# A graph attention edge loop: row sums and weighing on four steps at once, bias and maxima joined to scores by TensorE, gathers released by half blocks

### What is the reference?

```python
Q = (h @ Wq).reshape(n, H, HD)
K = (h @ Wk).reshape(n, H, HD)
V = (h @ Wv).reshape(n, H, HD)
score = jnp.einsum('ehd,ehd->eh', K[src], Q[dst]) / np.sqrt(HD) + edge_bias
m = jax.ops.segment_max(score, dst, num_segments=n)
ex = jnp.exp(score - m[dst])
denom = jax.ops.segment_sum(ex, dst, num_segments=n)
attn = ex / denom[dst]
out = jax.ops.segment_sum(attn[:, :, None] * V[src], dst, num_segments=n)
return out.reshape(n, DIM) @ Wp + bp
```

### What does the change do?

- Weighing and row sums run on four steps at once instead of two; the buffers of weighed rows and products are laid out for that.
- The factor 1/sqrt(32) is applied to Q in the first stage. The bias is added to the transposed scores on TensorE by a product with a matrix of zeros and ones, and scores, bias and minus the maxima are joined in one accumulation of three products, which the exponential reads from PSUM. VectorE's bias addition and subtraction go.
- The sums of steps 6 and 7 of a block are added to the accumulator by VectorE, like the others; the products with `keep_t` on TensorE and the copies of `put_sums` on ScalarE go.
- The gathered rows are released, and gathered again, by half blocks.
- The Q rows of block b+2 are picked whole in the slot of block b, with one load of registers, and the order of the work in the slots changes. Three blocks are taken out ahead of the loop.
- The bias is stored by rows in the first stage, without its transposes.

```diff
@@ first stage
-                nc.scalar.activation(q_parts[:, 2 * p:2 * p + 2, 0:DIM], q_two[(KV_TILES + p) % 5], ACT.Copy).then_inc(q_hi, 1)
+                nc.scalar.activation(q_parts[:, 2 * p:2 * p + 2, 0:DIM], q_two[(KV_TILES + p) % 5], ACT.Copy,
+                                     scale=SCALE).then_inc(q_hi, 1)
...
@@ edge loop
-        xw = sb("xw", [P, 4, XC], f32)
-        prod = sb("prod", [P, 2, 2, DIM], f32)
+        xw = sb("xw", [P, BLK, XC], f32)
+        prod = sb("prod", [P, HALF, DIM], f32)
...
+        PEEL = RING
+        TURNS = (BLOCKS - 2 - PEEL) // RING
+        TAIL = PEEL + RING * TURNS
...
@@ GpSimd
-                pool.wait_ge(kv_free, b + 1)
-                pool.sem_inc(pool_go, 1)
-                for j in range(BLK):
...
+                for h in range(2):
+                    pool.wait_ge(x_ready, 2 * b + h + 1)
+                    pool.sem_inc(pool_go, 1)
+                    for j in range(HALF * h, HALF * h + HALF):
+                        nc.gpsimd.indirect_dma_start(
+                            out=kv[:, q * BLK + j, :], out_offset=None, in_=dram["kv"],
+                            in_offset=bass.IndirectOffsetOnAxis(ap=idx[:, q, j:j + 1], axis=0)).then_inc(gathered[q], 16)
...
@@ TensorE
-                nc.tensor.transpose(score_t, score[:, q, :], ident[:]).then_inc(score_turned, 1)
...
+                pe.wait_ge(reduced, 2 * b + 2)
+                nc.tensor.matmul(score_t, score[:], ident[:], start=True, stop=False)
+                nc.tensor.matmul(score_t, spread, bias[q], start=False, stop=True).then_inc(score_turned, 1)
...
-                nc.tensor.transpose(max_e, seg_max, ident[0:L, 0:L]).then_inc(max_turned, 1)
...
+                nc.tensor.matmul(diff, ident[:], score[:], start=True, stop=False)
+                nc.tensor.matmul(diff, bias[q], spread, start=False, stop=False)
+                nc.tensor.matmul(diff, seg_max, minus, start=False, stop=True).then_inc(diff_ready, 1)
...
-            def add_sums(b, tile, j):
-
-
-                pe.wait_ge(acc_done, BLK * b + j + 1)
-                nc.tensor.matmul(o_ps[j % 4][:, 0:XC], keep_t[:], t_acc[:, bass.ds(tile[j - BY_PE], 1), :],
-                                 start=False, stop=True).then_inc(summed, 1)
...
+            def slot(b, turn, q, first, more, more2):
                 q1, q2 = (q + 1) % RING, (q + 2) % RING
...
+                n = 4 * b + 6
+                if more2:
+                    hot_rows(t2, q2, 0, n)
+                    ahead = regs(tiles[0:1, q2, :], tiles_in[q2], t2)
                 sums(b, 0, more)
+                if more2:
+                    pick_q(b + 2, q2, 0, ahead[0:2])
+                sums(b, 2, more)
                 if more:
...
+                    turn_score(b + 1, t1, q1)
+                    hot_mod(t1, q1, 0, n + (1 if more2 else 0))
                 if more2:
+                    pick_q(b + 2, q2, 1, ahead[2:4])
                 sums(b, 4, more)
...
                 if more2:
+                    hot_rows(t2, q2, 1, n + 2)
                 sums(b, 6, more)
                 if more:
+                    differences(b + 1, q1)
+                    hot_mod(t1, q1, 1, n + (3 if more2 else 1))
...
+                    pick_q(b + 2, q2, 2, ahead[4:6])
+                    pick_q(b + 2, q2, 3, ahead[6:8])
...
@@ ScalarE
-            def put_sums(b, j, tile):
-
-                act.wait_ge(summed, BLK * b + j + 1 + 4)
-                nc.scalar.activation(t_acc[:, bass.ds(tile[j - BY_PE], 1), :], o_ps[j % 4][:, 0:XC].unsqueeze(1),
-                                     ACT.Copy).then_inc(acc_done, 1)
...
+                if more2:
+                    hot_rows(q2, 0, n)
                 copy_cut(b, 0)
+                if more:
+                    hot_mod(0, n + (1 if more2 else 0))
                 copy_cut(b, 1)
                 copy_cut(b, 2)
+                if more2:
+                    hot_rows(q2, 1, n + 2)
+                copy_cut(b, 3)
                 if more:
...
+                    keep_max(b + 1)
                     exponential(b + 1)
...
+                    hot_mod(1, n + (3 if more2 else 1))
+                for j in range(4, BLK):
+                    copy_cut(b, j)
...
@@ VectorE
-            def subtract_max(b, q):
-                dve.wait_ge(max_turned, b + 1)
-                V.tensor_tensor(diff[:], score[:, q, :], max_e, ALU.subtract).then_inc(diff_ready, 1)
...
+                V.tensor_reduce(score[:, HALF * H * h:HALF * H * (h + 1)],
+                                prod[:].rearrange("p s (h d) -> p (s h) d", d=HD),
                                 axis=AX.X, op=ALU.add).then_inc(reduced, 1)
...
+                def weigh(h):
+
+                    dve.wait_ge(sum_made, BLK * b + HALF * h + HALF)
+                    js = slice(HALF * h, HALF * h + HALF)
+                    V.tensor_tensor(
+                        xw[:, js, :].rearrange("p s (h c) -> p s h c", c=HC),
+                        kv[:, q * BLK + HALF * h:q * BLK + HALF * h + HALF, DIM:KVC].rearrange("p s (h c) -> p s h c", c=HC),
+                        prob[:, HALF * H * h:HALF * H * (h + 1)].rearrange("p (s h) -> p s h", h=H).unsqueeze(3)
+                        .to_broadcast([P, HALF, H, HC]), ALU.mult).then_inc(x_ready, 1)
...
                 dve.wait_ge(prob_ready, b + 1)
                 weigh(0)
                 if more:
...
+                    multiply(b + 1, t1, q1, 2)
+                    multiply(b + 1, t1, q1, 3)
...
                 if more:
+                    reduce(b + 1, 1)
                 accumulate(0)
...
+                weigh(1)
                 accumulate(1)
...
                 accumulate(2)
                 if more:
+                    scan_forward(b + 1, t1, q1)
                 accumulate(3)
...
                 if more:
                     scan_back(b + 1, q1, True)
                 if more2:
...
+                    multiply(b + 2, t2, q2, 0)
+                accumulate(4)
                 if more2:
...
+                    multiply(b + 2, t2, q2, 1)
+                for j in range(5, BLK):
+                    accumulate(j)
+                if more2:
+                    reduce(b + 2, 0)
```

More of the change, by code:

```diff
@@ L25 @@
 EPS = 1e-5
+SCALE = float(1.0 / np.sqrt(HD))
 NT = 125
@@ L32 @@
 BLOCKS = STEPS // BLK
-BY_PE = 6
+HALF = BLK // 2
 RING = 3
@@ L240, in turn_tables @@
             def turn_tables(c):
[L241 to L244, removed]
+                if c >= 2:
+                    pe.wait_ge(tab_copied, c - 1)
+                nc.tensor.transpose(tab_ps[c % 2][:, 0:P], src_f[:, c, :], ident[:]).then_inc(tab_turned, 1)
             def neighbours():
@@ L317, in copy_tables @@
             def copy_tables(c):
-                for n, dst in enumerate((idx_t, bias_t)):
-                    act.wait_ge(tab_turned, 2 * c + n + 1)
-                    nc.scalar.activation(dst[:, c, :], tab_ps[n][:, 0:P], ACT.Copy).then_inc(tab_copied, 1)
+                act.wait_ge(tab_turned, c + 1)
+                nc.scalar.activation(idx_t[:, c, :], tab_ps[c % 2][:, 0:P], ACT.Copy).then_inc(tab_copied, 1)
             act.wait_ge(consts, 7)
@@ L516, in edge_loop @@
         modf = [factors[MOD_AT[n], c:c + BLK * P] for n, c in enumerate((RING * BLK * P, 1320, 1320 + BLK * P))]
-        grid_f = sb("grid_f", [P, P], f32)
+        grid_f = prod[:].rearrange("p s c -> p (s c)")[:, 0:P]
         grid = sb("grid", [P, P], bf16)
         idx = sb("idx", [P, RING, BLK], i32)
-        bias = sb("bias", [P, RING, BLK], f32)
+        bias = [flat[0:BLK, 660 + n * P:660 + (n + 1) * P] for n in range(RING)]
+        spread = flat[0:BLK, 1100:1100 + L]
+        minus = flat[0:L, 1930:1930 + L]
         tiles = sb("tiles", [1, RING, BLK], i32)
-        score = sb("score", [P, RING, L], f32)
-        diff = sb("diff", [P, L], f32)
+        score = sb("score", [P, L], f32)
         prob = sb("prob", [P, L], f32)
@@ L577, in edge_loop, with slots @@
         block = ctx.enter_context(nc.Block())
-        TURNS = BLOCKS // RING
+        PEEL = RING
+        TURNS = (BLOCKS - 2 - PEEL) // RING
+        TAIL = PEEL + RING * TURNS
+        def slots(eng, slot):
+            for b in range(PEEL):
+                slot(b, b // RING, b % RING, b == 0, True, True)
+            with eng.Fori(0, TURNS) as k:
+                for q in range(RING):
+                    slot(RING * k + PEEL + q, k + PEEL // RING, q, False, True, True)
+            for b in range(TAIL, BLOCKS):
+                slot(b, b // RING, b % RING, False, b + 1 < BLOCKS, b + 2 < BLOCKS)
         @block.gpsimd
@@ L621, in load_bias @@
             def load_bias(b, q):
-                sp.dma_start(bias[:, q, :], dram["bias_t"][:, bass.ds(b * BLK, BLK)]).then_inc(bias_in[q], 16)
+                sp.dma_start(bias[q], dram["bias_r"][bass.ds(b * BLK, BLK), :]).then_inc(bias_in[q], 16)
             def load_nq(b, q):
@@ L667, in slot @@
                 store_cut(b, 0)
-                store_cut(b, 1)
+            for b in range(3):
```

(148 more changed lines are left out.)

187 lines of the change are left out of this document (52 added, 135 removed).

### Where does the old version spend its time?

One profiled execution on the slowest core, in us unless ns is written; L12 is line 12 of the kernel. 1 busy time (PEld: TensorE's weight loads), 2 busy tenths in 40 slices (PEclk: granted clock), 3 DMA queues, 4 the chain that ended last, 5 costly groups with the idle time before them and its releaser, 6 DMA issues. The chain is left out here.

```text
span 1986.7 us, 48901 instructions
## 1 busy us (share of the span) xinstructions
PE 1770.8 (89%) x10178; PEld 1222.2 (62%) x10178; DVE 1654.1 (83%) x3685; ACT 1066.8 (54%) x2579; POOL 1129.8 (57%) x1249
## 2 busy tenths in 40 slices
PE   7968999998999999999999999999954799999997
PEld 5854555555555555555555555555532799999997
DVE  5577998988998898898998989888856688888886
ACT  5554555555555555555555555555541455555554
POOL 3045666666666666666666666666612455555553
PEclk9988999999999999999999999999985799999999
DMA  8626676666766766666666666666645111111110
GB/s 264 228 65 166 187 190 182 186 184 177 189 187 176 190 183 177 185 188 188 183 186 183 184 191 179 183 187 183 183 129 159 51 47 46 44 45 46 46 47 24
DMA packets 159388, 299.04 MB, mean 151 GB/s; under 512 B 54809, under 2 KB 91534, under 8 KB 159357
## 3 DMA queue, kind: packets, MB, share of 16 engines
q0 software_dynamic: 71792, 238.49, 43.5%
q1 hardware_dynamic: 84997, 57.92, 10.2%
q10 hardware_dynamic: 2568, 2.25, 0.4%
HBM read 266.96 MB, written 31.62 MB: 150 GB/s over the span
## 5 line engine op out<-in xcount | busy, mean ns | idle before, releaser
L600 POOL DMA_INDIRECT b_kv<-d_kv,b_idx x880 | 847.9, 964 | 466.9 <-issue 254.0
L773 PE MATMUL b_o_ps<-b_xw,b_sum_w 128*128 128x264 f32 x1760 | 513.2, 414 | 25.8 <-ACT b_lanes L886 20.5
L886 ACT ACTIVATE b_lanes<-b_o_ps 32x264 f32<-32x264 f32 x880 | 325.6, 381 | 320.7 <-DVE t_acc L1014 299.7
L726 PE MATMUL b_q_ps<-q_parts,b_pick_t 128*128 x2640 | 401.9, 283 | 54.6 <-issue 37.5
L726 PEld LDWEIGHTS b_q_ps<-q_parts,b_pick_t 128*128 128x128 bf16 x2640 | 256.1, 97 | 242.7 <-issue 168.6
L956 DVE TENSOR_TENSOR b_prod<-b_kv,b_q_ps 128x512 f32<-128x512 f32 x440 | 299.8, 681 | 125.1 <-DMA b_kv<-d_kv,b_idx 87.2
L773 PEld LDWEIGHTS b_o_ps<-b_xw,b_sum_w 128*128 128x128 f32 x1760 | 300.6, 191 | 136.7 <-issue 40.8
L1002 DVE TENSOR_TENSOR b_xw<-b_kv,b_prob 128x528 f32<-128x528 f32 x440 | 310.6, 706 | 1.4 <-PE b_o_ps L782 1.1
L962 DVE TENSOR_REDUCE b_score<-b_prod 128x16 f32<-128x512 f32 x440 | 298.8, 679 | 4.0
L1014 DVE TENSOR_TENSOR t_acc<-t_acc,b_o_ps 128x264 f32 x660 | 275.0, 417 | 9.4 <-DVE t_acc L1014 0.6
L860 ACT ACTIVATE b_pick_t<-b_hot_ps,b_one 128x512 bf16<-128x512 f32 x221 | 151.9, 687 | 135.6 <-PE b_hot_ps L744 113.8
(11 more groups left out here) (213 smaller groups left out, 2077.1 us busy)
## 6 DMA issues: line engine op xcount, KB each, us to landing
b_kv<-d_kv,b_idx POOLq DMA_INDIRECT x880
d_kv<-a_kvst SPq DMA_DIRECT2D x48, 260.0 KB, 3.5
n_t_in<-d_t SPq DMA_DIRECT2D x50, 128.9 KB
n_x_in<-in_x SPq DMA_DIRECT2D x50, 125.0 KB
out<-n_res SPq DMA_DIRECT2D x50, 125.0 KB
d_t<-t_acc SPq DMA_DIRECT2D x1, 5775.0 KB
a_raw<-in_xT SPq DMA_DIRECT2D x9, 640.0 KB, 6.5
b_lanes<-d_nq SPq DMA_DIRECT2D x111, 32.2 KB
```

Of the source, the lines that this page charges most:

```text
L600: nc.gpsimd.indirect_dma_start(out=kv[:, q * BLK + j, :], out_offset=None, in_=dram["kv"], in_offset=bass.IndirectOffsetOnAxis(ap=idx[:, q ...
L726: last = nc.tensor.matmul(q_ps[pair % 2][:, j % 2, :], pick_t[:, q, j * P:(j + 1) * P], q_parts[:, bass.ds(tile[j % 2], 1), part * DIM:(pa ...
L773: last = nc.tensor.matmul(o_ps[j % 4][:, 0:XC], sum_w[:, j * P:(j + 1) * P], xw[:, j % 4, :], start=True, stop=j < BY_PE)
L886: nc.scalar.activation(lanes[96:P, j, :], o_ps[j % 4][96:P, 0:XC], ACT.Copy).then_inc(cut_copied, 1)
```

### What were the times without the change?

| what | value |
|---|---|
| time, median of 3 runs | 1989.78 us (1983.8 to 1992.58) |
| profiled execution: its own time, its span | 1988.4 us, 1986.7 us |
| granted TensorE clock, mean of the span | 0.963 |
| TensorE busy | 1770.8 us (89%) |
| VectorE busy | 1654.1 us (83%) |
| ScalarE busy | 1066.8 us (54%) |
| GpSimd busy | 1129.8 us (57%) |
| bias added to the scores (L970), one | 217 ns |
| maxima subtracted (L992), one | 218 ns |

### What was predicted before the run?

VectorE sets the edge loop's pace, busy 10.50 of 11.86 us per block, TensorE almost as full; mostly from waits, 0.7 us saved per block times 110 is 77 us, giving 1912 us, range 1855 to 1980 us (8 in 10).

### Faster or slower?

The edit saved 3.3% of the run time.

| | before | after |
|---|---|---|
| time, median | 1989.3 us | 1924.13 us (1921.11 to 1925.93) |
| ratio to before, 95% interval | | 0.9674 (0.9648 to 0.9699) |
| span of the profiled execution | 1986.7 us | 1919.4 us |
| distance of two blocks in the edge loop, mean | 11.94 us | 11.43 us |
| first backward scan of the loop | 158.3 us | 147.8 us |

A forecast was written before the change was run, and what follows sets the result against it.

The forecast's parts named there:

- The step on waits: Edge loop: the gain must come from waits, VectorE's 0.72 us per block for gathered rows and 14.2 us in all for TensorE.
- new waits: Edge loop: the exponential behind the eighth sum and three TensorE products, ScalarE's later copies behind the exponential; no separate size.
- The step on VectorE's work: VectorE in the edge loop: work hardly changes, 0 to 0.2 us saved per block.
- four joined instructions: VectorE: four weighings into two and four row sums into two, about 0.13 us fixed each, save about 0.5 us per block.
- two dropped ones: VectorE: dropping the bias addition and the subtraction, about 0.22 us each, saves 0.4 us per block.
- two more additions: VectorE: the two additions that move there, 417 ns each, give back 0.83 us per block.
- the products for bias and maxima: TensorE: sheds 1.4 us per block and takes back three small products, about 0.8 us.
- The way to the other side: Edge loop: chain of TensorE, exponential and copies becomes the bound, 12.2 us per block, about 2027 us; slower given 0.14.

### Why was the prediction right, and where its sum was off?

The forecast was 1912 us in a range of 1855 to 1980 us, with 77 us saved, all of it in waits of the edge loop; 1924 us and 65 us were measured.

**The main cause.** Gathering by half blocks took VectorE's wait for gathered K and V rows out of the loop. Before, GpSimd could gather a block again only when all eight steps were weighed, and the first product of a block, which needs all eight gathers, waited 42.3 us in 59 blocks for rows; after, it waits for none. With this part alone in the kernel before, 1987.87 us became 1952.2 us. With this part undone in the changed kernel, 1924 us became 1996.74 us, slower than before. So the release by halves is necessary for all of the gain, and brings 36 of the 65 us by itself. Part of what it does the prediction did not see: eight times in the loop GpSimd pauses about 2 us between two gathers, before and after. Before, each pause was followed by a wait for rows and a block of 12.5 to 14.8 us, together some 17 us above the median block of 11.82 us; after, no wait and no long block follows.

**The step on waits: right in cause, and larger than forecast.** The prediction said that the gain must come from waits: that for rows goes, and new waits eat part of it, which left 0.7 us a block. VectorE's waits for other engines and transfers were 67.0 us in 59 blocks, 1.1 us a block, and after the change none is left. With the release by halves as the only change some 0.5 us a block went to another wait, for the maxima that stand in TensorE's queue. In the whole change that wait is gone too, and VectorE's own instructions fill the block. This is read from the traces; no run adds the remaining parts one by one. Together, on top of the halves, they take the time from the first to the last backward scan from 1265.6 to 1245.6 us, and the first scan from 157.2 to 147.8 us.

**The step on VectorE's work: mis-sized.** The prediction counted 0.5 us a block for four joined instructions, 0.4 us for two dropped ones and 0.83 us for two more additions, a saving of 0 to 0.2 us. VectorE's busy time rose by 0.23 us a block. With its waits for its own additions, its own part of a block rose by 0.6 us, from about 10.8 to 11.4 us. Two terms were off:

- The additions, most of all. One was priced at its duration, 0.42 us. Between other instructions it costs 0.34 us, so the six before held VectorE for about 2.1 us a block. After, three stand in a row, each waiting for the one before, at 0.57 us each (712.58 to 714.29 us in the changed kernel's trace), and two more stand in a pair (0.91 us); the eight hold it for 3.6 us. The two that moved thus cost 1.5 us, not 0.83 us. With VectorE busy for 94.4% of the loop and waiting only for itself, this lies on the path.
- A joined instruction was credited with 0.13 us, the fixed part of the profiled duration. A weighing of 0.70 us is followed 0.62 us after its start by the next instruction, so part of the duration is overlapped already, and what a join saves is read from the distance of two starts: 0.06 to 0.07 us, 0.26 us for the four, half of what was credited. The Trainium skill says so, on its page "Perfetto Trace Analysis" under "Optimizing Scalar/DVE Operations": the engine's overhead per instruction is about half of what the profiled duration shows, because the acknowledgement of the write overlaps with the next instruction. The trace agrees: by the 60 ns that this page of the Trainium skill gives for VectorE on SBUF, four joins would save an estimated 0.24 us. With weighing and row sums split again, a block at the full clock grew by only 0.12 us, since the additions then wait less for each other.

The two dropped instructions gave the 0.4 us (0.29 and 0.13 us between starts). On TensorE's side the products for bias and maxima were put at 0.8 us; from 500 to 1200 us they are busy 126.1 us in 61.5 blocks where the two transposes before took 33.6 us in 59, which is 1.5 us more a block.

Together the loop saved 0.51 us a block where 0.7 us was forecast: 55 instead of 77 us. The sum came that near because two errors offset each other, waits that gave more and additions that cost more than reckoned, and that is luck.

**A term that the sum lacked: the start.** The first backward scan came at 147.8 instead of 158.3 us, so 10.5 us were saved ahead of the loop. VectorE enters the edge loop 4.6 us earlier (its first fill of the tables starts at 125.2 instead of 129.8 us), and between the first block's products it no longer stands 5.61 us waiting for picked Q rows. These 10.5 us, too, brought the total nearer to the forecast without having been forecast.

**The way to the other side: the wrong danger.** The prediction feared the chain of the eighth sum, ScalarE's copy and the exponential, at 12.2 us a block and 2027 us. The chain is there (the eighth sum waits 0.54 us for the copy of the fourth) but ends before VectorE needs it: in one block the exponential ends at 703.12 us, and VectorE, at a row sum since 702.91 us, begins to weigh at 704.05 us. The danger was TensorE's clock, which the prediction did not mention. Moving the two additions to VectorE, with nothing else, made the kernel before 178 us slower (2166.32 us): TensorE stood idle 1.83 us ahead of the sums, the granted clock behind the gap was 0.50, and its mean over the loop 0.76. Gathering by halves as well did not help (2168.31 us). Giving TensorE two products with zeros in that gap brought the clock back to 0.99 and the time to 2007.64 us. The Trainium skill's page "TensorE: Matmul & The Clock Gate", under "What's actually happening", states that the clock follows how busy the engine has lately been, with two levels; the traces agree, with 0.50 and 1.00 as the clock of short stretches. The changed kernel has the same two additions on VectorE but keeps 0.99, and part of that is due to the joined operations: with them split, the mean clock in the loop was 0.95, 34 of 109 distances between the scans of neighbouring blocks rose above 12.3 us, nearly all of them right after a stretch at the lower clock, and the kernel took 1962.63 us. Which of the other parts (the products that TensorE gained, the new order) holds the rest of the clock was not taken apart.

### What carries over to other kernels?

When a ring of buffers is released whole, follow one round from release to rows landed: in the changed kernel with the release of whole blocks put back, eight gathers in a row and their landing took 14.5 us, more than a block's 12 us, and the kernel lost 73 us by it, more than the whole change had gained. Price instructions by the distance of two starts in the place where they will stand, not by their durations: a join was worth half of what its duration promised, and an addition right behind the one it depends on cost 0.57 instead of 0.34 us. Before work is taken off TensorE, look at the gaps that this leaves: a part that is right in the whole change can be 178 us wrong alone.

### What did the runs show of the hardware that was not expected?

- TensorE's clock fell anew in every block. In the kernel with the two additions moved alone, each block had a gap of 1.83 us ahead of its sums and a stretch at 0.50 behind it, and the loop stayed at 13.6 us a block to the end. Filling the gap with 1.2 us of useless products saved 159 us. The low clock is not what makes the gap: at the full clock TensorE worked on the zeros for 1.2 us of it and then still waited 0.6 us for weighed rows.
- GpSimd paused 2.0 to 2.1 us between two gathers once in 104 gathers, before and after the change. Nothing was run to find out why.
- Most gathers hold GpSimd for 0.94 to 0.95 us, but one in a block can take longer: 1.48 us in the changed kernel, 1.78 us with the release of whole blocks put back. The mean rose from 965 to 1004 ns with the change. Nothing was run to find out why.
